# Moving the shared expert of a mixture-of-experts layer from the token phase to the final phase

## The diff under test

The shared expert leaves `ffn_tokens`, whose engines then run norms, router, choice, ranks and scatter, group after group; it stores x + h0 as `base`. The split shared weights move to buffers that live to the end. `combine` becomes `shared_and_combine`: it loads h back by groups, transposes and splits it, computes the shared expert for a group, adds it to the base tile, and then adds the gathered rows. The gathers keep their two buffers and their order.

```diff
 # ffn_tokens, SyncE
-            load_and_store_h(0)
-            with sp.Fori(0, G - 1) as g:
-                load_and_store_h(g + 1)
-                store_base(g)
-            store_base(G - 1)
+            with sp.Fori(0, G) as g:
+                sp.wait_ge(residual_done, g * GT)
+                sp.dma_start(x2[:], ...).then_inc(x2_loaded, 16)
+                sp.wait_ge(h_done, g * GT + GT)
+                sp.dma_start(h_dram[...], h[:]).then_inc(h_stored, 16)
+                sp.wait_ge(residual_done, g * GT + GT)
+                sp.dma_start(base_dram[...], residual[:]).then_inc(base_stored, 16)
 # ffn_tokens, VectorE
+            def group(g, column, with_next):
+                choose(g, column)
+                if with_next:
+                    token_stats(g + 1, column + 3)
+                weights_and_ranks(g)
+                if with_next:
+                    layernorm(g + 1)
+                    dve.wait_ge(base_stored, 16 * g + 16)
+                    for t in range(GT):
+                        residuals(g + 1, t)
+                    rmsnorm(g + 1)
+                    for t in range(GT):
+                        turned_low(g + 1, t)
 # ffn_tokens, TensorE
+            def group(g):
+                for t in range(GT):
+                    turn_h(g, t)
+                router(g)
+                turn_logits(g)
+                ranks(g)
 # shared_and_combine, ScalarE
+            def group(g, b, with_next):
+                for f in range(SF):
+                    act.wait_ge(gu_filled, g * SF + f + 1)
+                    if f >= 2:
+                        act.wait_ge(inner_done, g * SF + f - 1)
+                    nc.scalar.activation(silu[:, f % 2, :], gate_up[:, f % 2, 0, :], ACT.Silu)...
+                    if with_next:
+                        turned_high(g + 1, 1 - b, f)
+                    act.wait_ge(inner_done, g * SF + f + 1)
+                    nc.scalar.activation(inner_hi[:, f, :], inner[:, f % 2, :], ACT.Copy)...
+                for t in range(GT):
+                    s, m = t % 2, 2 * g + t // 2
+                    act.wait_ge(added[s], K * m + K)
+                    act.dma_start(out[...], total[:, s, :]).then_inc(stored[s], 16)
 # shared_and_combine, VectorE, after inner, turned_low(g + 1) and inner_lo of the four f
+                for t in range(GT):
+                    s, m = t % 2, 2 * g + t // 2
                     dve.wait_ge(base_loaded[s], 16 * m + 16)
+                    dve.wait_ge(down_filled, g * GT + t + 1)
+                    nc.vector.tensor_tensor(total[:, s, :], down_ps[:, t % 2, :], total[:, s, :], ALU.add)...
                     dve.wait_ge(gathered[s], 16 * K * m + 16 * K)
                     for k in range(K):
                         ...
                         nc.vector.scalar_tensor_tensor(out=total[:, s, :], in0=rows[:, s, k, :], scalar=w,
                                                        in1=total[:, s, :], op0=ALU.mult, op1=ALU.add)...
 # shared_and_combine, TensorE
+            def group(g, b, i, with_next):
+                pe.wait_ge(turn_lo, g * GT + GT)
+                for f in range(SF):
+                    pe.wait_ge(inner_done, g * SF + max(f - 1, 0))
+                    for w in range(2):
+                        for c in range(DC):
+                            mm3(nc.tensor, gate_up[:, f % 2, w, :], ...)
+                    if with_next:
+                        turn_h(g + 1, 1 - b, i + b, f)
+                for t in range(GT):
+                    down(g, t)
```

More of the change, by code:

```diff
@@ L771, in ffn_tokens @@
     G = T // BANK
-    SF = SH // P
-    TURN_LAG = 2
     with ExitStack() as ctx:
@@ L784, in ffn_tokens @@
         w_raw = sb("w_raw", [P, 3 * DC * SH])
-        w_hi = sb("w_hi", [P, 3, DC, SH], F32R)
-        w_lo = sb("w_lo", [P, 3, DC, SH], F32R)
         router_raw = sb("router_raw", [P, DC, P])
@@ L813, in ffn_tokens @@
         residual = sb("residual", [P, GT, D])
-        base = sb("base", [P, GT, D])
         hT_hi = sb("hT_hi", [P, DC, BANK], F32R)
@@ L836, in ffn_tokens @@
         pool_scratch = sb("pool_scratch", [P, 5])
[L837 to L840, removed]
         turn = ps("turn", [P, 2, DC, P])
-        gate_up = ps("gate_up", [P, 2, 2, BANK])
+        logitsT_ps = ps("logitsT_ps", [P, BANK])
         small = ps("small", [P, GT, P])
@@ L854, in ffn_tokens @@
         turn_filled, turn_hi, turn_lo = sem("turn_filled"), sem("turn_hi"), sem("turn_lo")
-        router_zeroed = sem("router_zeroed")
         zeros_made, table_zeroed, entry_step, token_copied, scattered = (
@@ L864, in ffn_tokens @@
             sem("hot_done"), sem("chosen_done"), sem("rank_filled"), sem("rank_done"), sem("count_done"))
-        gu_filled, silu_done, inner_done, inner_hi_done, inner_lo_done = (
-            sem("gu_filled"), sem("silu_done"), sem("inner_done"), sem("inner_hi_done"), sem("inner_lo_done"))
-        down_filled, base_done = sem("down_filled"), sem("base_done")
         block = ctx.enter_context(nc.Block())
@@ L873, in _ @@
             sp.dma_start(w_raw[:], shared_w).then_inc(loaded, 16)
-            sp.wait_ge(router_zeroed, 1)
+            sp.wait_ge(zeros_made, 1)
             sp.dma_start(router_raw[:, :, 0:E], router_w).then_inc(loaded, 16)
             sp.dma_start(norm_raw[:], norm_rows).then_inc(loaded, 16)
-            def load_and_store_h(g):
+            sp.wait_ge(zeros_made, 5)
+            sp.dma_start(table_dram.rearrange("(p n) o -> p (n o)", p=P), zeros[:]).then_inc(table_zeroed, 16)
+            with sp.Fori(0, G) as g:
                 sp.wait_ge(residual_done, g * GT)
@@ L883, in load_and_store_h @@
                   .then_inc(h_stored, 16)
-            def store_base(g):
-                sp.wait_ge(base_done, g * GT + GT)
-                sp.dma_start(base_dram[bass.ds(g, 1)].rearrange("o (t p) d -> p (o t) d", p=P), base[:]) \
+                sp.wait_ge(residual_done, g * GT + GT)
+                sp.dma_start(base_dram[bass.ds(g, 1)].rearrange("o (t p) d -> p (o t) d", p=P), residual[:]) \
                   .then_inc(base_stored, 16)
-            sp.wait_ge(zeros_made, 4)
-            sp.dma_start(table_dram.rearrange("(p n) o -> p (n o)", p=P), zeros[:]).then_inc(table_zeroed, 16)
-            load_and_store_h(0)
-            with sp.Fori(0, G - 1) as g:
-                load_and_store_h(g + 1)
-                store_base(g)
-            store_base(G - 1)
             sp.wait_ge(h_stored, 16 * G)
@@ L901, in _ @@
         def _(pool):
-            nc.gpsimd.memset(router_raw[:], 0.0).then_inc(router_zeroed, 1)
+            nc.gpsimd.memset(router_raw[:], 0.0).then_inc(zeros_made, 1)
             nc.gpsimd.memset(ident[:], 0.0).then_inc(made, 1)
@@ L919, in _ @@
             nc.gpsimd.iota(token_i[:], pattern=[[P, NT]], base=0, channel_multiplier=1).then_inc(zeros_made, 1)
-            pool.wait_ge(zeros_made, 3)
+            pool.wait_ge(zeros_made, 4)
             nc.gpsimd.tensor_copy(token[:], token_i[:]).then_inc(zeros_made, 1)
-            pool.wait_ge(zeros_made, 4)
+            pool.wait_ge(zeros_made, 5)
             def norms(g):
@@ L957, in _ @@
             act.wait_ge(loaded, 48)
-            nc.scalar.activation(w_hi[:].rearrange("p w c n -> p (w c n)"), w_raw[:], ACT.Copy) \
+            nc.scalar.activation(keep.shared_hi[:].rearrange("p w c n -> p (w c n)"), w_raw[:], ACT.Copy) \
                 .then_inc(w_hi_done, 1)
             nc.scalar.activation(router_hi[:], router_raw[:], ACT.Copy).then_inc(w_hi_done, 1)
-            def square_sums(g):
+            with act.Fori(0, G) as g:
                 for t in range(GT):
@@ L967, in square_sums @@
                         .then_inc(squared, 1)
-            def turned_highs(g):
                 for t in range(GT):
@@ L974, in turned_highs @@
                 act.wait_ge(logitsT_filled, g + 1)
[L975 to L987, removed]
+                nc.scalar.activation(logitsT[:], logitsT_ps[:], ACT.Copy).then_inc(logitsT_copied, 1)
                 act.wait_ge(logits_filled, g + 1)
                 nc.scalar.activation(logits[:], small[:, :, 0:E], ACT.Copy).then_inc(logits_copied, 1)
-                shared(g, 1)
                 act.wait_ge(less_done, g + 1)
                 nc.scalar.activation(top_exp[:], top_less[:], ACT.Exp).then_inc(exp_done, 1)
[L993 to L1004, removed]
         @block.vector
@@ L1014, in _ @@
             dve.wait_ge(w_hi_done, 2)
-            nc.vector.tensor_tensor(w_lo[:].rearrange("p w c n -> p (w c n)"), w_raw[:],
-                                    w_hi[:].rearrange("p w c n -> p (w c n)"), ALU.subtract) \
+            nc.vector.tensor_tensor(keep.shared_lo[:].rearrange("p w c n -> p (w c n)"), w_raw[:],
+                                    keep.shared_hi[:].rearrange("p w c n -> p (w c n)"), ALU.subtract) \
                 .then_inc(w_lo_done, 1)
@@ L1043, in residuals @@
             def residuals(g, t):
+                dve.wait_ge(h0_done, g * GT + t + 1)
```

(223 more changed lines are left out.)

## The computation

```python
x = x + attention(layernorm(x))
h0 = layernorm(x); h = rmsnorm(h0) * norm_w                # 4096 tokens x 512
scores = softmax(h @ router_w.T)                           # 32 experts
topk_w, topk_ids = top_k(scores, 4); topk_w /= topk_w.sum()
routed = sum_k topk_w[k] * (silu(h @ w1g[e_k]) * (h @ w1u[e_k])) @ w2[e_k]    # inner width 256
shared = (silu(h @ sg) * (h @ su)) @ sd                    # the shared expert, inner width 512
out = x + h0 + routed + shared
```

## Baseline

| what | value |
|---|---|
| time, median of 3 runs (lowest, highest) | 4468.04 us (4465.06, 4478.99) |
| span of the profiled execution | 4502.7 us |
| PE (TensorE) busy | 3549.1 us, 79% |
| DVE (VectorE) busy | 2780.3 us, 62% |
| ACT (ScalarE) busy | 1818.2 us, 40% |
| POOL (GpSimd) busy | 1104.9 us, 25% |

### Its profile

One profiled execution on the slowest core, in us unless ns is written; L12 is line 12 of the kernel. 1 busy time (PEld: TensorE's weight loads), 2 busy tenths in 40 slices (PEclk: granted clock), 3 DMA queues, 4 the chain that ended last, 5 costly groups with the idle time before them and its releaser, 6 DMA issues. The chain is left out here.

```text
span 4502.7 us, 75787 instructions
## 1 busy us (share of the span) xinstructions
PE 3549.1 (79%) x21026; PEld 3007.4 (67%) x21027; DVE 2780.3 (62%) x6881; ACT 1818.2 (40%) x5403; POOL 1104.9 (25%) x1670
## 2 busy tenths in 40 slices
PE   2888888889988788888889888578838888889900
PEld 1778877777877677877678877466626666667700
DVE  3678787678777778777778786455443333333444
ACT  2455554445554455554455454223213333333200
POOL 1110100110100110100110100233334544545276
PEclk7899999889999899989899999789969999999955
DMA  8010101010000110101110100443424344443277
GB/s 303 14 42 21 41 22 47 35 42 21 30 33 34 48 42 21 37 26 43 38 42 21 38 25 29 92 56 56 52 95 144 140 144 142 160 150 126 92 228 226
DMA packets 111032, 337.29 MB, mean 75 GB/s; under 512 B 16817, under 2 KB 17201, under 8 KB 105681
## 3 DMA queue, kind: packets, MB, share of 16 engines
q1 hardware_dynamic: 51472, 191.12, 14.3%
q0 software_dynamic: 31808, 94.60, 6.7%
q10 hardware_dynamic: 27648, 50.34, 2.9%
HBM read 241.04 MB, written 94.96 MB: 75 GB/s over the span
## 5 line engine op out<-in xcount | busy, mean ns | idle before, releaser
L397 POOL TENSOR_TENSOR at_sums_eps<-at_sums,at_att_eps 128x4 f32<-128x4 f32 x256 | 54.1, 212 | 2066.8 <-ACT at_squares L439 2066.8
L462 ACT ACTIVATE at_probs<-at_slot,at_shift,at_rstd 128x128 f32<-128x128 f32 (+7 forms) x512 | 426.6, 833 | 279.7 <-DVE at_shift L581 273.8
L410 ACT ACTIVATE at_pT_hi<-at_turn 128x512 fp32r<-128x512 f32 (+3 forms) x768 | 350.8, 494 | 420.3 <-PE at_turn L753 418.5
L753 PE MATMUL at_turn<-at_ident,at_probs 128*128 128x128 f32 x2304 | 373.2, 290 | 159.4 <-DVE at_probs L592 153.6
L439 ACT ACTIVATE at_squares<-at_slot 128x128 f32<-128x128 f32 x1024 | 269.8, 278 | 485.3 <-PE at_slot L45 485.3
L491 DVE TENSOR_TENSOR at_pT_lo<-at_turn,at_pT_hi 128x512 fp32r<-128x512 f32 (+3 forms) x768 | 401.5, 550 | 54.6 <-ACT at_pT_hi L410 49.3
L578 DVE TENSOR_REDUCE at_row_max<-at_slot 128x1 f32<-128x128 f32 (+7 forms) x512 | 382.8, 748 | 11.0 <-PE at_slot L685 10.5
L753 PEld LDWEIGHTS at_turn<-at_ident,at_probs 128*128 128x128 f32 x2304 | 259.7, 146 | 188.9 <-issue 164.6
L43 PE MATMUL at_pv<-at_pT_hi,at_lat_hi 128*128 128x256 f32 (+1 forms) x1280 | 369.7, 289 | 3.4 <-DVE at_oT_lo L491 3.1
L44 PE MATMUL at_pv<-at_pT_lo,at_lat_hi 128*128 128x256 f32 (+1 forms) x1280 | 363.5, 284 | 0.0
L45 PE MATMUL at_pv<-at_pT_hi,at_lat_lo 128*128 128x256 f32 (+1 forms) x1280 | 362.0, 283 | 0.0
(11 more groups left out here) (270 smaller groups left out, 10178.5 us busy)
## 6 DMA issues: line engine op xcount, KB each, us to landing
ex_w_raw<-in_w SPq DMA_DIRECT2D x32, 1536.0 KB, 7.4
scratch_y<-ex_y ACTq DMA_DIRECT2D x160, 256.0 KB
at_wqk_hi<-scratch_w_hi SPq DMA_DIRECT2D x32, 640.0 KB, 3.9
at_wqk_lo<-scratch_w_lo SPq DMA_DIRECT2D x32, 640.0 KB, 5.1
at_wvo_hi<-scratch_w_hi SPq DMA_DIRECT2D x32, 512.0 KB, 3.6
at_wvo_lo<-scratch_w_lo SPq DMA_DIRECT2D x32, 512.0 KB, 4.4
pw_raw<-in_attn_w SPq DMA_DIRECT2D x8, 1280.0 KB, 8.2
at_x_in<-in_x SPq DMA_DIRECT2D x4, 2048.0 KB, 10.7
```

The lines of the kernel that those rows point to most:

```text
L410: nc.scalar.activation(dst, src, ACT.Copy, **more).then_inc(signal, 1)
L462: nc.scalar.activation(probs[:, u % 3, 0:width], banks("scores", u)[:, 0:width], ACT.Exp, bias=shift[:, u % 2:u % 2 + 1], scale=rstd[:, t, ...
L753: last = nc.tensor.transpose(turn[:, w % 2, k - blocks[0], :], probs[:, (u - 2) % 3, k * P:(k + 1) * P], ident[:])
```

## Measured

The edit cost 2.0% of the run time.

The changed kernel took 4563.31 us (median of four runs, 4552.14 to 4566.49) where the kernel before took 4469.34 in runs beside it: a ratio of 1.020, 95% interval 1.0183 to 1.0218, so some 94 us slower.

A forecast was written before the change was run, and what follows sets the result against it. The prediction took the next x load to bound the token phase (-80 us) and TensorE's matmuls the final phase (+125 us): sum +45, so 4512 us, between 4455 and 4560; slower by over 0.3% given 0.70.

The forecast's parts named there:

- -80 us in the token phase: Token phase: seven periods of about 42 us, the last routing and 16 scatters end near 3189 instead of 3268 us.
- +125 us in the final phase: Final phase: eight groups of matmuls take 312 us where the gathers took 180, with similar ends.
- the step that failed: Final phase: matmuls of 39 us a group hide the gathers, which take 22 us a group.
- the matmul term: Final phase, per group: 96 gate and up matmuls 24 us, 48 down matmuls 12 us.
- the period, 42 us: Token phase: 28 us from h to the next x behind two stores, 12.3 to finished h, 2 of routing steps.
- The other side: Token phase: transfers overlap, arithmetic of some 33 us sets the period, 142 us saved, 4451 us; faster by over 0.3% given 0.18.

## Looking back

### Why the prediction was right in direction and too small

The forecast was slower, 4512 us, from -80 us in the token phase and +125 us in the final phase. It came out slower, at 4563, just outside the range's 4560. The larger term was the final phase, as forecast, but it was put too small.

**The main cause.** Moved out of the token phase, the shared expert's matmuls were replaced there by waiting, and in the final phase they waited as well, in both cases for the kernel's own buffers. With four buffers for gathered rows and totals instead of two the changed kernel took 1.0028 times the time of before instead of 1.0200; with a second buffer for the table entries as well it took 0.9923. These two kinds of waits thus make up the whole loss of 94 us. Whether the same buffers would help the kernel before was not tried, so it is not shown that moving the shared expert is worth anything by itself.

**The final phase: the step that failed.** The prediction took the gathers as hidden behind the matmuls, and put a group at 39 us: 36 of matmuls, and 3 more for transposes and for waiting behind the four tiles' additions. The trace has 45.5 us, and VectorE still waited 61.2 us for gathered rows. Rows and totals had two buffers, so the gathers of a group's third and fourth tile began only when its first and second were added. The additions then ended late, and with them the stores, the base loads and the h load that stand behind each other. With four buffers for each (they were widened together, so which of the two counts is open) TensorE needed 35.8 us a group, as the matmul term said. So the mis-sized term is the wait: 9.7 us a group instead of at most 3, of which about 8 were idle time and about 2 matmuls that ran slower. By runs with and without the moved work the phase grew by about 162 us, not 125.

**A wait that was not the cause.** TensorE's only large wait in the changed kernel's final phase is for h, the normed tokens: 58.6 us in seven pieces. Issuing those loads a group earlier changed nothing (ratio 1.0222 against 1.0200): the same 59 us came back as a wait for the product of SiLU and up. Two chains ended within a few us of each other, and a trace names only the last.

**The token phase: the right size by luck.** The prediction took the load of the next group's tokens x, behind two stores, as what sets the period, 42 us: 28 from h to x, and 14 of arithmetic. The measured saving, 73 us (54 to 92) with the shared expert left out, holds its 80. But VectorE waited for x only 16.6 us in all. What set the period of 38.7 us was the scatter, which the prediction counted only at the end of the phase: VectorE waited 64.8 us for the earlier group's scatter before it could write the next entries. With two buffers for the entries the token phase fell by 49 us, and the period to 32.2 us. Only then did x set it, and in a period of that run x was there 19 us after h instead of 28. So two errors partly offset each other: a load put too long, and a scatter left out of the period.

The Trainium skill, page "DMA: Bandwidth & Descriptors", section "Specifications", gives 512 bytes as the least transfer for line rate, and says that smaller ones are read, modified and written. The scatter moves 4 bytes an element, and its last pieces landed some 13 us after the last issue; the trace shows that it lands late, but not why.

**The other side** did not come. The forecast's alternative, 4451 us, supposed that the transfers overlap so well that the arithmetic sets a period of 33 us; VectorE waited little for x, but the scatter held the period at 38.7.

The Trainium skill, page "Trainium Kernel Development and Optimization", section "Best Practices", advises two buffers so that transfers overlap with compute. Beside 36 us of matmuls a group two were not enough here: the run with four was 1.7% faster.

### What to carry to other kernels

Putting work beside waiting engines pays only if both sides can run apart for as long as one group lasts: count the buffers between them before summing busy times, and follow each buffer's circle (free, issue, land, use) once around. Work that leaves a phase uncovers every wait it had hidden there, so list all the semaphores that the remaining loop waits for, also those whose engine looked idle. And before a long wait in a trace is blamed, ask which other chain ends just before it: removing the last of two waits may move the time and save none.

### What the runs showed of the hardware

- TensorE's granted clock was lower where there were gaps: 0.92 of full speed between the first and the last gate and up matmul of the changed final phase, with TensorE idle for 57 of 342 us, 0.99 with four buffers, when it was busy 272 of 274 us, and 0.55 over the changed token phase (busy 81 of 300 us). Right after one gap of 11.24 us the granted clock was 0.50 (its lower level, 1.2 GHz), and matmuls of 512 columns took 0.63 us instead of 0.39. Against the run with four buffers the gaps cost more (55 us) than the slower matmuls (13 us).
- A scatter can land long after it was issued: the last of 16 scatters of 4-byte elements was issued at 2928.68 us and landed at about 2942.1, and from 2931 to 2942 the trace shows no busy engine and no DMA packet.
- Loads of 1 MB of x took very different times. In the kernel before, one load took 25 us behind one store. In the changed kernel, one behind two stores was used 12.5 us after its issue, without a wait, and in stretches of about 1 us the transfers of that place moved up to 387 GB/s. With two buffers for the entries one took 17.7 us. What makes the difference was not tried.
- The kernel before ran at medians of 4469, 4479 and 4497 us in three sets of runs, so only ratios within one set are compared here.
